# First attention stage of a four-layer network: where in a step ScalarE scales the next tile's input rows

## What was changed

`scale_input` moves in ScalarE's list from behind `square` and the `in_tile(KV_TILE, ...)` entry to the place right behind `scale_probs`. Its steps, its operations and all the waits stay. In steps 1, 3 and 7 it then precedes `keep_values`, `keep_turned` and `square`, and in tile 1 `high_kv`. No other engine's list changes.

```diff
-            march(VTS, STEPS, [(exponentials, later(at_query, 5)), (scale_probs, later(at_query, 6)),
-
+            march(VTS, STEPS, [(exponentials, later(at_query, 5)), (scale_probs, later(at_query, 6)), (scale_input, [1, 3, 7]),
                                (keep_values, later(at_plain, 1)), (keep_turned, later(at_norm, 3)),
                                (prepare, range(STEPS)), (keep_probs, later(at_query, 7)), (square, at_norm),
                                in_tile(KV_TILE, high_kv, KV_HIGH),
-                               (scale_input, [1, 3, 7]), in_tile(EARLY_TILE, scale_early, EARLY_SCALE),
+                               in_tile(EARLY_TILE, scale_early, EARLY_SCALE),
```

## The program it belongs to

```python
def _div_clamp_fp8(x, scale):
    y = jnp.clip(x.astype(jnp.float32) / scale, -FP8_MAX, FP8_MAX)
    y = y.astype(jnp.bfloat16).astype(jnp.float32)
    return _fp8_roundtrip(y)
def _fp8_linear_pertensor(x, wq, w_scale, in_scale):
    xq = _div_clamp_fp8(x, in_scale)
    return jnp.einsum('bsi,oi->bso', xq * in_scale, wq) * w_scale
...
ln_out = _ln(hidden_states, ln_w, ln_b)
q  = _ln(_fp8_linear_pertensor(ln_out, wq, wq_scale, q_in_scale).reshape(b, s, g, hpg, d), qln_w, qln_b)
k  = _ln(_fp8_linear_pertensor(ln_out, wk, wk_scale, k_in_scale).reshape(b, s, g, d), kln_w, kln_b)
v  = _fp8_linear_pertensor(ln_out, wv, wv_scale, v_in_scale).reshape(b, s, g, d)
core = _gqa(q, k, v).reshape(b, s, nh * d)
qx = _ln(_fp8_linear_pertensor(ln_out, wqx, wqx_scale, qx_in_scale).reshape(b, s, g, hpg, d), qxln_w, qxln_b)
kx, vx = jnp.split(jnp.einsum('bsi,oi->bso', cond, w_kv_x), 2, axis=-1)   # kx is normalised too
xout = _gqa(qx, kx, vx).reshape(b, s, nh * d)
catq = _div_clamp_fp8(jnp.concatenate([core, xout], axis=-1), proj_smooth)
return jnp.einsum('bsi,oi->bso', catq, wproj) * (proj_in_scale * proj_w_scale)
```

## The kernel as it stood

| | |
|---|---|
| median of 3 runs | 1532.01 us (1531.9 to 1533.05) |
| profiled execution, span | 1532.24 us, 1530.5 us |
| TensorE (PE) busy, whole span | 1439.0 us (94%) |
| stretch 36 to 260 us: PE, DVE, ACT, POOL busy | 212.98, 194.46, 191.32, 151.34 us of 224.00 |
| granted TensorE clock in that stretch | 0.99 of full |
| input scaling, L717 | 64 activations, median 392 ns, 22.3 to 421.1 us |
| squares, L739 | 96, idle before them 15.7 us on PE bank L409, 32 times |

### One profiled run, no edit

One profiled execution on the slowest core, in us unless ns is written; L12 is line 12 of the kernel. 1 busy time (PEld: TensorE's weight loads), 2 busy tenths in 40 slices (PEclk: granted clock), 3 DMA queues, 4 the chain that ended last, 5 costly groups with the idle time before them and its releaser, 6 DMA issues. The chain is left out here.

```text
span 1530.5 us, 22220 instructions
## 1 busy us (share of the span) xinstructions
PE 1439.0 (94%) x6908; PEld 1035.4 (68%) x6910; DVE 893.1 (58%) x1940; ACT 762.5 (50%) x2116; POOL 528.4 (35%) x519
## 2 busy tenths in 40 slices
PE   3999998899989999999999999999977999999998
PEld 1677777787875555557777879776755666665656
DVE  7888988888874342323464454554677555553322
ACT  4888888888882211110343434344347555554210
POOL 2667677877761000000533434322111333321000
PEclk9999999999999999999999999999988999999999
DMA  5211000200006411112100000000251000011120
GB/s 199 70 52 60 8 5 1 95 2 1 2 1 250 188 51 49 54 49 83 66 1 1 1 1 1 28 1 8 98 196 46 1 1 1 1 29 35 52 66 20
DMA packets 21303, 71.65 MB, mean 47 GB/s; under 512 B 3858, under 2 KB 6290, under 8 KB 18244
## 3 DMA queue, kind: packets, MB, share of 16 engines
q1 hardware_dynamic: 12980, 57.37, 10.0%
q10 hardware_dynamic: 8208, 12.87, 2.6%
HBM read 69.01 MB, written 1.22 MB: 46 GB/s over the span
## 5 line engine op out<-in xcount | busy, mean ns | idle before, releaser
L1190 ACT ACTIVATE l0f_silu<-bank 128x512 f32<-128x512 f32 x48 | 28.5, 597 | 199.5 <-PE bank L1114 183.1
L828 POOL TENSOR_TENSOR l0a_stepped<-l0a_y,l0a_m 128x512 f32<-128x512 bf16 x64 | 74.0, 1156 | 94.7 <-DVE l0a_m L575 93.6
L1293 DVE TENSOR_TENSOR l0f_product<-l0f_silu,bank 128x512 f32<-128x512 f32 x48 | 32.9, 687 | 124.3 <-ACT l0f_silu L1190 124.2
L856 POOL TENSOR_TENSOR l0a_head_rstd<-l0a_head_var,all_minus_half 128x4 f32<-128x4 f32 x96 | 101.4, 1060 | 7.6 <-DVE l0a_head_var L597 7.6
L427 PEld LDWEIGHTS bank<-l0a_k_t,l0a_q_t 128*128 128x128 f32 x512 | 63.2, 191 | 48.5 <-ACT l0a_q_t L753 44.7
L767 ACT ACTIVATE l0a_work<-bank,l0a_neg_max 128x128 f32<-128x128 f32 x256 | 90.0, 369 | 1.3 <-DVE l0a_neg_max L610 1.3
L1126 PEld LDWEIGHTS bank<-all_weights_a,l0f_hidden 128*128 128x128 f32 x384 | 72.9, 190 | 25.2 <-issue 17.0
L1730 DVE TENSOR_TENSOR all_weights_a<-bank,all_cols 128x512 f32<-128x512 f32 x64 | 43.9, 690 | 77.9 <-PE bank L1559 45.9
L1126 PE MATMUL bank<-all_weights_a,l0f_hidden 128*128 128x256 f32 x384 | 88.9, 379 | 0.0
L427 PE MATMUL bank<-l0a_k_t,l0a_q_t 128*128 128x128 f32 x512 | 72.1, 284 | 16.6 <-ACT l0a_q_t L753 16.2
L2318 PE MATMUL bank<-l3a_f_xn_t,all_weights_b 128*128 128x512 f32 x192 | 86.2, 593 | 0.0
(11 more groups left out here) (434 smaller groups left out, 3817.1 us busy)
## 6 DMA issues: line engine op xcount, KB each, us to landing
l0f_spread<-l0f_weights ACTq DMA_DIRECT2D x32, 192.0 KB, 2.8
all_weights_a<-in_l_w_q SPq DMA_DIRECT2D x2, 2048.0 KB, 14.4
l0f_spread<-l0f_weights ACTq DMA_DIRECT2D x32, 128.0 KB, 2.8
all_weights_b<-in_l_e_gate_up SPq DMA_DIRECT2D x1, 3200.0 KB, 10.5
all_weights_b<-in_l_e_gate SPq DMA_DIRECT2D x1, 3072.0 KB, 10.1
all_weights_a<-in_l_e_up SPq DMA_DIRECT2D x4, 768.0 KB, 6.9
all_weights_a<-in_l_e_down SPq DMA_DIRECT2D x1, 3072.0 KB, 15.3
l3a_spread<-l3f_weights SPq DMA_DIRECT2D x10, 256.0 KB, 3.4
```

The lines of the kernel that those rows point to most:

```text
L828: done = g.tensor_tensor(stepped[:, 0:n], value, step, ALU.add)
L856: g.tensor_tensor(head_rstd[:, m % 2, :], head_var[:, m % 2, :], res.minus_half[:, 0:HU], ALU.pow)\
```

## Measured

The edit hardly moved the run time (-0.28%).

The changed kernel takes 1528.80 us (median of 9 runs, 1524.01 to 1529.55) against 1532.48 us before (9 runs, 1531.02 to 1533.50): ratio 0.9972, 95% interval 0.9962 to 0.9982. It is faster by 3.7 us, a third of the 11 us that were forecast, and outside the range. The profiled run of the changed kernel happens to be its fastest (1524.01 us against 1532.24 us for the profiled run before), so the two traces differ by more than the medians do.

What follows compares the result with a forecast made beforehand. The prediction took ScalarE to hold up a nearly full TensorE. Its terms, 21 x 0.56 + 6 x 0.42 = 14.3 us, were cut to about three quarters, 11 us: 1521 us, range 1516.5 to 1527.5.

Steps and rivals of the forecast that it cites:

- the 11 us that were forecast: Gain expected from the moved scaling: about three quarters of the 14.3 us upper bound, giving a time of 1521 us.
- an idle hole of ScalarE: ScalarE's idle time: 0.92 us before step 1's square, 0.42 us before step 3's key, 0.53 us before step 7's value.
- The price of 0.42 to 0.58 us for one part: Claimed gain per moved part: up to 0.58 us in step 1, nearly all of that in step 7, 0.42 in step 3.
- TensorE's wait for the turned query: Before the scores, first 500 us: 27 waits, 16.2 us in all, put down to ScalarE; the gain was to stay below this.
- One such wait goes with each moved part: Claim that TensorE's 27 query waits in the first 500 us match the 27 moved parts, about one each.
- the sum: Upper bound on the gain over all 27 moved parts: 21 x 0.56 + 6 x 0.42 = 14.3 us.
- about three quarters: Share of the 14.3 us counted on, as first tiles, weight-preparation tiles and perhaps VectorE are bound otherwise; gives 11 us.
- the possible next limit: VectorE in the six tiles with three parts: busy 194.46 of 224.00 us, almost no idle time in steps 0 to 3.
- The way to a slower kernel: Square, key and value 0.16 us or more later, TensorE waiting for normalised rows: costs 4 us, 1536 us; slower 0.02.

## Looking back

### Why the prediction was right in its direction and wrong in its size

The change makes the kernel faster by 3.7 us (1532.48 to 1528.80 us, ratio 0.9972, 0.9962 to 0.9982), not by 11 us, because VectorE, with the rstd (reciprocal root of the variance) that GpSimd computes for it, becomes the limit as soon as ScalarE stops holding the exponentials back. A tile is here the time from one addition to x on VectorE to the next, and a moved part is one pair of ScalarE's scaling activations; tiles 8 to 12 have three moved parts, tile 13 two, tiles 1 to 7 one, and three stand ahead of the first addition. In tiles 9 to 12 of the changed kernel VectorE's waits come to 1.7 of 99.6 us, and all four take 24.9 us. The load on VectorE decides what the same move of ScalarE's work is worth. In tile 12, in us (old order: the scaling where it was; new order: the scaling moved; a split is VectorE's helper that quantises rows):

| VectorE's work | old order | new order | worth |
|---|---|---|---|
| one operation and one drain less in each split | 25.45 | 23.71 | 1.74 |
| as it is | 25.45 | 24.91 | 0.54 |
| more (16-bit rows stored with gaps) | 25.31 | 25.32 | 0 |

ScalarE's own pace in the old order is 25.4 to 25.5 us in all three rows (from one of its value copies to the second one after it). In the last row VectorE is behind ScalarE and catching up, so its tile can be shorter than that.

Point by point:

- That two small activations fit into an idle hole of ScalarE, and that the square, key or value behind them loses little, was right: the holes ahead of them are filled. The price of 0.42 to 0.58 us for one part agrees in the sum: with one operation of each split taken off VectorE, a tile with three moved parts is shorter by 1.74 us than in the old order, against 0.58 + 0.58 + 0.42 = 1.58 us read from the timeline. There TensorE had become the limit, so 1.74 us is a lower bound.
- That TensorE's wait for the turned query would shrink was right: 16.2 us became 7.1 us. That this shrinkage is time won was wrong. Of these 9.1 us, 2.8 us arrived at the stage's end. Part of the rest came back in other gaps of TensorE: its waits for normalised rows rose from 10.6 to 11.9 us, and its gaps ahead of projections from 0.3 to 1.8 us; where the remaining 3.5 us went is not traced. ScalarE's waits for VectorE's variance rose from 5.5 to 12.7 us. The clearest single place is tile 9: TensorE's wait for the query fell there from 1.70 to 0.17 us, and the tile took 24.92 us before and 24.91 us after, since VectorE had not waited for ScalarE in it.
- "One such wait goes with each moved part", from 27 waits and 27 parts, was a coincidence of two counts. Looked at by tile, tiles 3, 4 and 5 had no wait for the query before the change although each has a moved part; tile 6 had three waits with one part, and tile 14 two waits with none. Tiles 1 to 8 together gained 0.5 us, where the sum had put 0.56 us into each of tiles 1 to 7 and about 1.5 us into tile 8. In tiles 6 to 8 VectorE waits 2.6 to 3.7 us per tile for GpSimd's rstd, which ScalarE's order doesn't touch.
- The failing step is the discount to "about three quarters". TensorE's removed wait was counted as time won, with a quarter taken off for all other limits. VectorE was named as the possible next limit, and its busy share of 87% and lack of idle time in steps 0 to 3 were read, but no number was made of it. Before the change VectorE's waits in tiles 9 to 12 were 4.2 us (2.6 for ScalarE, 1.2 for GpSimd, 0.4 issue), and only the 2.6 us that ended with ScalarE could be won, where the sum had 6.2 us for the 12 parts of these tiles. By tile these waits for ScalarE were 0, 0.41, 1.05, 1.12 and, in tile 13, 1.07 us, and the gains 0.01, 0.34, 0.53, 0.54 and 0.34 us. Over the whole stage VectorE had waited 9.5 us for the exponentials: a bound below the 14.3 us of the sum, but still an upper bound, of which 2.8 us came.
- Why even that idle time was not all won is read from the traces and not shown by an experiment. VectorE's quantising operations met GpSimd's wide ones more often, and the time beyond 0.23 us each rose from 26.0 to 31.0 us. But this growth is not simply lost time: VectorE comes to wait for GpSimd's rstd. In tiles 9 to 12 of the changed kernel, 12 of its 24 normalisings start within 0.06 us of the end of their rstd (7 of 24 before), 8 of them soon after a lengthened operation, so a shorter operation would have left a wait in its place. Moving the operations apart brought the collisions down to 8.5 us and made VectorE wait 5.2 us per tile for the rstd (1556.24 us), and a layout with gaps made the collisions worse. How much the collisions cost by themselves stays open.
- That the single buffer of squares is the new limit, which the new wait suggests, is wrong: with two buffers tiles 9 to 12 stayed at 24.92 to 24.97 us and the kernel took 1529.84 us.
- The way to a slower kernel, by delayed squares and keys, did not come about: no tile became longer by more than 0.05 us.

### What to carry to other kernels

Before a removed wait is counted as time won, look at the next fullest engine in the same stretch, at its waits by releaser and tile by tile: here VectorE's 2.6 us of waiting for ScalarE bounded the gain (1.4 us), not TensorE's 6.3 us of waiting in the same four tiles. Such a bound is no estimate, as waits for a third engine may move in. Equal totals (27 waits, 27 moved parts) are not a match until each wait is found beside its part. VectorE's busy time for the same work grew here when another engine sped up; operations of one shape with a wide spread of durations (226 to 1227 ns) give it away. A lengthened operation right ahead of a wait, or of an operation that starts just as its input is ready, may hide a wait, so a busy share near full does not show that the engine's own work is the limit.

### What the runs showed of the hardware

- VectorE's operations on 128x256 elements of 16 bits take 0.23 us in the clear and up to 1.2 us when one of GpSimd's 128x512 tensor operations is running; every long one ended 0.08 to 0.09 us behind GpSimd's. Operations that start together with the wide one (five before) or in its last 0.16 us (six) stayed short. They ran at 0.23 us beside GpSimd's small 128x4 operation (26 of the 51 short ones before). The page "SBUF — State Buffer" of the Trainium skill states in its section "SBUF: two separate sides" that the loser of the shared pair is blocked for the whole instruction, which the wide operations bear out.
- Storing the 16-bit rows with every second element unused did not free them: minimum 0.31 us, median 1.24 us. By the page "VectorE: DVE Perf Modes" of the Trainium skill, section "Mode 2×_2P — use both read ports for one tensor", a one-source operation in SBUF can use both read ports without packed pairs; the trace agrees with that, in that the waits remain.
- TensorE's granted clock falls to 1.2 GHz for pieces of 3 to 14 us, most of this time between 1050 and 1200 us, where TensorE itself has gaps (busy 38.59 of 50 us in one such stretch). The pieces differ between runs: about 45 us in all in the profiled run before and 34 us in that of the changed kernel. Of the 8.3 us between the two traces 5.5 us arise behind the stage, where no instruction differs.
